# VectorE takes picks and slots of the third batch ahead of five maxima in the last joined round

**Profile.** The page is one execution under the profiler, slowest core; times in us unless marked ns, Lnnn a source line. Parts: engine busy times, 40 slices in busy tenths (PEclk is TensorE's granted clock), DMA queues, the critical chain, the costliest instruction groups (busy, mean ns, idle before and its releaser), DMA issues.

```text
span 307.3 us, 6965 instructions
## 1 busy us (share of the span) xinstructions
PE 271.3 (88%) x2076; PEld 200.6 (65%) x2076; DVE 203.0 (66%) x621; ACT 158.8 (52%) x462; POOL 158.2 (51%) x154
## 2 busy tenths in 40 slices
PE   6999999898997899697846889999999999999980
PEld 2567477466774577376523468888888887778870
DVE  4388776678767885873362166677676779980196
ACT  4438188435864298353523256666666665780000
POOL 1720000002555455556777777688887888888000
PEclk9599999999999999997995899999999999999996
DMA  6890299999999994997295549998999989666953
GB/s 209 273 325 7 54 309 332 340 385 302 267 270 289 318 257 138 313 342 204 96 310 200 158 131 265 212 193 154 162 152 189 164 156 147 71 75 76 286 180 102
DMA packets 63657, 64.61 MB, mean 210 GB/s; under 512 B 5069, under 2 KB 60562, under 8 KB 63632
## 3 DMA queue, kind: packets, MB, share of 16 engines
q1 hardware_dynamic: 52928, 49.07, 56.4%
q0 software_dynamic: 10704, 15.24, 26.3%
HBM read 35.93 MB, written 28.84 MB: 211 GB/s over the span
## 4 chain that ended last, share of the span: by engine, by line
PE 54%; DVE 16%; DMA 9%; issue 8%; ACT 7%; POOL 4%; SPq 1%; DVEq 0%; ACTq 0%; POOLq 0%
PE bank L1274 10%; PE bank L1288 7%; PE bank L950 4%; PE bank L1265 4%; POOL slot_rows L609 3%; PE bank L1056 3%; DMA sum<-stage 2%; DVE rmax L1417 2%; PE bank L962 2%; DMA arena<-sum 2%; PE bank L1026 2%; PE bank L981 2%; PE bank L1024 2%; PE bank L1282 2%; PE bank L978 2%
## 5 line engine op out<-in xcount | busy, mean ns | idle before, releaser
L600 POOL DMA_INDIRECT slot_rows<-stage x48 | 48.3, 1006 | 33.4 <-issue 5.8
L1274 PE MATMUL bank<-arena,stage 128*128 (+1 forms) x256 | 53.0, 329 | 0.0
L634 POOL DMA_INDIRECT sum<-kz,stage x26 | 40.2, 1547 | 10.6 <-issue 7.4
L1274 PEld LDWEIGHTS bank<-arena,stage 128*128 128x128 f32 x256 | 40.2, 190 | 0.9 <-issue 0.2
L1288 PE MATMUL bank<-arena,stage 96*128 (+1 forms) x128 | 40.3, 397 | 0.0
L851 ACT ACTIVATE stage<-bank 128x256 f32<-128x256 f32 x64 | 24.6, 384 | 23.6 <-PE bank L1265 23.2
L1417 DVE TENSOR_REDUCE rmax<-bank 128x2 f32<-128x512 f32 (+1 forms) x48 | 30.7, 684 | 4.6 <-PE bank L981 4.1
L1612 DVE SCALAR_TENSOR_TENSOR stage<-stage,bank 128x96 f32<-128x96 f32 x64 | 16.2, 253 | 21.9 <-ACT stage L861 21.0
L589 POOL COPY stage<-slot_idx 128x16 uint32<-128x16 uint32 x2 | 0.4, 198 | 57.7 <-DVE slot_idx L1501 57.7
L634 POOL DMA_INDIRECT sum<-stage x17 | 26.3, 1546 | 6.2 <-issue 3.7
L950 PE MATMUL bank<-arena 128*128 128x512 f32 (+1 forms) x64 | 25.6, 524 | 3.0 <-ACT arena L664 2.9
(11 more groups left out here) (200 smaller groups left out, 587.1 us busy)
## 6 DMA issues: line engine op xcount, KB each, us to landing
slot_rows<-zero_row SPq DMA_DIRECT2D x8, 1040.0 KB, 12.1
stage<-slot_rows SPq DMA_DIRECT2D x64, 130.0 KB
arena<-in_gate_up SPq DMA_DIRECT2D x10, 768.0 KB, 12.9
arena<-in_down SPq DMA_DIRECT2D x5, 768.0 KB, 14.5
sum<-zero_row SPq DMA_DIRECT2D x3, 1152.0 KB, 12.8
arena<-sum SPq DMA_DIRECT2D x12, 256.0 KB, 6.4
arena<-in_gate_up SPq DMA_DIRECT2D x2, 864.0 KB, 6.8
arena<-in_wmod SPq DMA_DIRECT2D x1, 1024.0 KB, 6.4
```

Of the source, the lines that this page charges most:

```text
L600: pool.indirect_dma_start(slot_rows, bass.IndirectOffsetOnAxis(ap=idx[:, t, k:k + 1], axis=0), src[:, t, :], None, bounds_check=last_slot, ...
L634: pool.indirect_dma_start(sums[a], where, ye_ring[e % RING], None, compute_op=ALU.add).then_inc(added[a], 16)
L1274: last = mm(bank[2 + q % 2][:, 0:GU + 1], xeT[:, q % 2, k * CAP:(k + 1) * CAP], expert_w[:, s - 1, k * (GU + 1):(k + 1) * (GU + 1)], start ...
```

**Timings so far.**

- median of 3 runs: 310.37 us (309.44 to 310.72)
- profiled execution, its span: 309.11 us, 307.3 us
- busy: PE, DVE, ACT, POOL: 271.3, 203.0, 158.8, 158.2 us
- chain that ended last: PE 54%, DVE 16%, DMA 9%, issue 8%, ACT 7%, POOL 4%
- scatters of the first three batches (L600): 48, 1006 ns each
- scatters of the fourth batch (L609): 16, 975 ns each

**Computes.**

```python
h = layernorm(x) * (1 + ca) + sa
x = x + ga * attention(h)                    # 16 heads of 16, causal
h = layernorm(x) * (1 + cb) + sb
probs = softmax(h.reshape(-1, H) @ router_weight.T)          # 64 experts
topw, topi = top_k(probs, 8);  topw = topw / topw.sum(-1)
pos = (rank of each pick in its expert, in token order) - 1
xe = zeros(E, 128, H).at[topi, pos].set(h repeated 8 times, mode='drop')
ye = down(silu(g) * u)                       # g, u = split(xe @ gate_up)
x = x + gb * (sum over the 8 picks of valid * ye[topi, pos] * topw)
```

**Change tried.** In the last joined round the output projection of the third batch signals after each tile (`p_o_front`, `p_o`), each tile into a bank of its own, and VectorE makes the residual and its statistics tile by tile. Picks and slots of the third batch stand before the maxima 7 to 11 (picks stood behind maximum 8, slots behind maximum 9). TensorE has the router ahead of chunk 8 and the ranks right behind chunk 9; chunks 10 and 11 move behind the values. In all rounds the reciprocal of the sums comes after the slots' maximum. On GpSimd the third batch's scatters wait for no steps, and two waits of the second batch's scatters are gone.

```diff
-            def beside_last_attention(n):
...
-                elif n == 14:
+                elif n == 14 and b < B - 3:
                     pool.wait_ge(v_sel, it)
-                elif n == 15:
+                elif n == 15 and b < B - 3:
                     pool.wait_ge(v_max, 12 * it + 10)
...
                             beside(b, K * t + k)
-                        elif b == B - 2:
-                            beside_last_attention(K * t + k)
...
-            def o_proj(ts, n, alt):
+            def o_proj(ts, n, alt, signal=p_o):
...
-                last.then_inc(p_o, 1)
+                last.then_inc(signal, 1)
...
-                o_proj(ALL, it, 0)
+                o_proj((0,), it, 0, p_o_front)
+                o_proj((1,), it, 1)
                 scores_for_max(it, 2, 5, b)
                 keep_warm(6)
                 scores_for_max(it, 5, 7, b)
                 h2_transposes(b, ALL, it, 0)
                 scores_for_max(it, 7, 8, b)
                 last_neg_transposes(0)
+                router(ALL, it, 0)
                 scores_for_max(it, 8, 9, b)
-                router(ALL, it, 0)
                 pe.wait_ge(a_negT, B)
                 last_scores(0)
                 last_scores(1)
                 rows_transposes(ALL, 0)
-                scores_for_max(it, 9, 11, b)
+                scores_for_max(it, 9, 10, b)
+                ranks(ALL, it, 0)
                 last_scores(2)
                 last_values(0, 0)
                 last_scores(3)
-                ranks(ALL, it, 0)
                 last_values(0, 1)
+                scores_for_max(it, 10, 11, b)
+                last_values(0, 2)
                 scores_for_max(it, 11, 12, b)
-                last_values(0, 2)
                 last_values(0, 3)
...
+            def residual_by_tile(b, n):
+
+                dve.wait_ge(s_mb, 48)
+                for t, done, count in ((0, p_o_front, 1), (1, p_o, n)):
+                    dve.wait_ge(done, count)
+                    xt = x_sb[:, TPB * b + t, :]
+                    link(V.tensor_tensor(r2[:, t, :], back_bank("o", t)[:, t * H:(t + 1) * H], gaB[:, b, :], ALU.mult))
+                    link(V.tensor_tensor(xt, xt, r2[:, t, :], ALU.add))
+                    link(V.bn_stats(stats[:, t, :], xt))
+                for t in ALL:
+                    link(V.bn_aggr(mv2[:, t, :], stats[:, t, :]))
+                V.tensor_scalar(rs2[:, 0, :], mv2[:, :, 1], EPS, None, ALU.add).then_inc(v_x2, 1)
...
             def slots(b, ts, n, alt):
 
                 a = tiles(ts)
-                dve.wait_ge(a_sum, TPB * b + ts[-1] + 1)
-                link(V.reciprocal(rows_of(b)[:, a, H + 1], sum8[:, a]))
                 dve.wait_ge(p_cum, n)
...
                 for t in ts:
                     link(V.max(code8[:, t, :], code[:, 0, t, :]))
+                dve.wait_ge(a_sum, TPB * b + ts[-1] + 1)
+                link(V.reciprocal(rows_of(b)[:, a, H + 1], sum8[:, a]))
...
+            def last_joined_round():
...
+                maxima(it, 0, 2)
+                residual_by_tile(b, it)
+                maxima(it, 2, 3)
+                finish_rstd(ALL, it)
                 maxima(it, 3, 4)
-                if not more:
-                    split_maxima(it, (0,))
-                maxima(it, 4, 9)
+                split_maxima(it, (0,))
+                maxima(it, 4, 7)
                 picks(b, ALL, it, 0)
...
-                    maxima(it, 9, 10)
-                    slots(b, ALL, it, 0)
-                    maxima(it, 10, 12)
-                    split_maxima(it, (1,))
+                slots(b, ALL, it, 0)
+                maxima(it, 7, 12)
+                split_maxima(it, (1,))
```

More of the change, by code:

```diff
@@ L260, in adaln_moe_program @@
         p_o = sem("o_proj_done")
+        p_o_front = sem("first_tile_of_third_batch_projected")
         v_x2 = sem("x2_variance")
@@ L538, in _ @@
             pool.wait_ge(s_fill, 16 * (8 + NACC))
-            def beside_last_attention(n):
[L541 to L549, removed]
-                elif n == 14:
-                    pool.wait_ge(p_o, B + 1)
             def beside(b, n):
@@ L1546, in _, with one_round @@
             refine(rs1[:, :, 2 * TPB:])
-            def one_round(it, more):
+            def one_round(it):
                 b = it - 1
@@ L1553, in one_round @@
                 low(it, 1)
-                if more:
-                    normalise(it + 1)
+                normalise(it + 1)
                 q_copy(it, 0)
@@ L1562, in one_round @@
                 finish_rstd(ALL, it)
+                maxima(it, 3, 9)
+                picks(b, ALL, it, 0)
+                maxima(it, 9, 12)
+                split_maxima(it)
+                slots(b, ALL, it, 0)
+            def last_joined_round():
+                it, b = B - 1, B - 2
+                rope_tile(it, 0)
+                rope_tile(it, 1)
+                low(it, 0)
+                low(it, 1)
+                q_copy(it, 0)
+                attention_out(b, ALL, (4, 5))
+                q_copy(it, 1)
+                maxima(it, 0, 2)
+                residual_by_tile(b, it)
+                maxima(it, 2, 3)
+                finish_rstd(ALL, it)
                 maxima(it, 3, 4)
-                if not more:
-                    split_maxima(it, (0,))
-                maxima(it, 4, 9)
+                split_maxima(it, (0,))
+                maxima(it, 4, 7)
                 picks(b, ALL, it, 0)
-                if more:
-                    maxima(it, 9, 12)
-                    split_maxima(it)
-                    slots(b, ALL, it, 0)
-                else:
-                    maxima(it, 9, 10)
-                    slots(b, ALL, it, 0)
-                    maxima(it, 10, 12)
-                    split_maxima(it, (1,))
+                slots(b, ALL, it, 0)
+                maxima(it, 7, 12)
+                split_maxima(it, (1,))
             with dve.Fori(1, B - 1) as it:
                 clear()
-                one_round(it, True)
+                one_round(it)
             clear()
-            one_round(B - 1, False)
+            last_joined_round()
             clear()
```

**After the run.** The kernel now needs 1.1% less time.

The changed kernel took 307.45 us (median of 30 runs, 303.28 to 312.32), the kernel before 309.57 us beside it (median of 30, 307.50 to 316.18); the ratio is 0.9893 with a 95% interval of 0.9868 to 0.9919. Each ratio here takes, of either kernel, only the runs within about 1.5% of its own fastest (18 of these 30, and 25 of the 30 before), which favours the kernel with the wider spread. Over all 30 the medians are 2.12 us apart, 0.7%. The profiled execution of the changed kernel took 309.55 us, above its median, for a reason ahead of the change: TensorE's granted clock was 0.50 from 24 to 32 us, where it was 1.00 in the trace of before, and the last joined round begins 2.62 us later. The joined rounds ahead of it take the same time in both: VectorE's first copies of q are 33.4 us apart from round to round, with the reciprocal in either place.

A forecast was written before the change was run, and what follows sets the result against it. GpSimd's scatter queue and the fourth batch's attention and router chain meet at tile 7; with the queue 3.5 us earlier, tile 7's slots bind. Taking 1.5 us off 310.37 gave 308.9 us, range 307.7 to 310.4.

The forecast's parts named there:

- the third batch's slots would come 2.5 us earlier: Third batch, VectorE: earlier statistics, fewer maxima ahead and earlier ranks were to bring its slots 2.5 us earlier.
- the statistics of the residual: Third batch, VectorE: residual by tile, not after the whole projection (1.55 us wait), was to give statistics some 0.9 us earlier.
- the ranks' wait: Ahead of the third batch's slots: the 1.23 us wait for ranks, expected to come up earlier in TensorE's order.
- the waits in the queue: GpSimd, between 138.87 and 148.75: spread waits among the third batch's scatters, said to cost 0.96 us.
- the queue would be ready 3.5 us earlier: GpSimd's scatter queue: earlier slots and removed waits gain about 3.5 us, making it ready before tile 7.
- tile 7's slots would then bind: Fourth batch: slots, not GpSimd's queue, set the last ten scatters; second split and tile 7 about 0.6 us earlier, at 165.8.
- The way to the other side: Ranks stay at 136.49, five maxima (3.07 us) delay the split, tile 7 1.8 us later: 311.2 us; slower given 0.08.
- I take 1.5 us off 310.37: Whole kernel: final step, subtracting 1.5 us from the starting time 310.37, with experts and sums following the earlier scatters.
- the start of tile 7's scatters: GpSimd, last ten scatters: start at 166.1 to 166.6, 1.3 to 1.8 us earlier, 0.3 to 0.8 us behind the slots.

**Why the prediction was right in its mechanism and wrong in its size.**

Times here are counted from VectorE's first copy of q in the last joined round.

**Main cause.** The kernel is faster because the last ten scatters of the fourth batch, which wait for tile 7's slots (eight of tile 7, two of tile 6), start earlier, and with them the experts and the sums. In the kernel before GpSimd's queue set that start: 22 scatters at 1.28 us each, from the third batch's slots on, could not be through before tile 7's slots were ready. The change starts this queue 2.51 us earlier and takes its waits out, so that now tile 7's slots set the start. That is worth 1.22 us where TensorE's clock is cut to 1.2 GHz behind the second split of the maxima, the step of VectorE from which the fourth batch's attention goes on (50.31 against 49.09). It is worth 2.0 us where the clock is not cut. There the changed kernel, with five matmuls that nothing reads put into a wait of TensorE, had tile 7's first scatter at 47.61; the kernel before, with eight such matmuls and its scatters freed of their waits, had it at 49.60, although its slots were done at 47.67. The old order thus makes no use of a fast chain, the new one does. The time follows this start: in the ten traces of the two kernels and their variants the time from the first copy of q to the end is 184.77 us where tile 7's first scatter came at 47.61, 186.66 to 188.00 us where it came at 48.38 to 49.60, and 189.68 to 189.90 us where it came at 50.31 to 51.14.

**What the prediction had right.** It said the third batch's slots would come 2.5 us earlier: 2.51. (On the way a new wait of 0.92 us for the router's scores, ahead of the picks, was not in its sum; the statistics of the residual came 0.7 us earlier and not 0.9, and the ranks' wait shrank from 1.23 to 0.51 us. That the total came out so close is in part luck.) It put the waits in the queue at 0.96 us: the sixteen scatters now take 19.19 us from first to last and before took 20.11, so 0.92. It said the queue would be ready 3.5 us earlier: the sixteenth scatter starts at 37.93 instead of 41.36, 3.43. It said that tile 7's slots would then bind, 0.6 us earlier than before: GpSimd waits 1.42 us for them, and they are 0.52 us earlier. The Trainium skill's page Perfetto Trace Analysis, section "DMA Instruction — SWDGE (GPSIMD)", says that a GpSimd DMA ends in the profile when its descriptors are written and not when the data have moved. The trace agrees: the last scatter's row has 0.98 us, and its rows are in HBM 2.22 us after its start. In the kernel before these were 0.97 and 2.60 us, so 1.23 us of what is gained at the landing come from the start and 0.38 us from a shorter way to HBM, which no run here explains.

**The way to the other side did not come.** It was that the ranks stay where they were, the five maxima behind the slots delay the second split, and tile 7 comes 1.8 us later. The ranks came 2.74 us earlier (first step of the slots at 16.13 instead of 18.87), with TensorE making them right behind chunk 9, and the split came 0.82 us earlier in spite of the five maxima.

**The step that failed** is the last one, "I take 1.5 us off 310.37", and both of its terms were off. The 310.37 is the median of three runs of the kernel before; thirty runs gave 309.57, so 0.80 us of the miss were in the starting value. The 1.5 us were 0.62 too few: the medians are 2.12 us apart. With 309.57 to start from, the same 1.5 us would have given 308.07, and 307.45 would have been well inside a range as wide; as it is, it lies 0.25 us under the range.

The 1.5 us carried the start of tile 7's scatters in one trace (1.3 to 1.8 us earlier, measured 1.22) over to the time of every execution. Two things vary that it took as fixed. The chain from the second split to tile 7's slots is 26.7 us in the changed kernel's trace with the clock cut and 25.2 us in the one with the five matmuls, without the cut; before, the queue hid that difference, now it goes into the time, so that the gain at the scatters is 1.2 to 2.0 us. And behind the last scatter the first pair of traces differs once more, by 1.28 us in the read of the sums (6.64 and 5.36 us), which cannot be put down to the change. Which of these makes the 2.12 us of the runs stays open: no run but the profiled one of each kernel shows where its clock was cut, and the changed kernel with the five matmuls had the same ratio to before, 0.9893 (6 runs, 0.9827 to 0.9959), as without them.

**Which part does it.** By the traces: with the residual made for both tiles at once, tile 7's first scatter came at 48.38 with the clock full behind the split, against 47.61, so making it by tile is worth about 0.8 us there. With picks and slots behind the maxima again it came at 49.37 against 49.09 with the clock cut: 0.3 us, as the slack is in the chain then. At full clock, with the old order, the queue would hold it at about 48.8, an estimate from that kernel's first scatter of the third batch at 20.71 and 22 scatters of 1.28 us, so the early picks and slots would be worth about 1.2 us only there. With the scatters tied to the attention's steps again, the sixteenth of the third batch started at 41.03 instead of 37.93, so 3.1 of the 3.4 us were lost; most of it is a wait of 2.17 us for the second split, which now stands behind the five maxima.

By the times, with the residual at once the ratio to before was 0.9959 and with the ties back 0.9963, against 0.9893 for the whole change, but with picks and slots late it was 0.9904. So the runs show no loss from putting picks and slots back behind the maxima. The intervals are 0.5 to 1.1% wide and overlap in all these cases. Freeing the scatters alone brought no gain in the times either: 312.40 us and, with the eight matmuls, 312.09 us, against 309.59 us. Its trace with the matmuls, though, takes 187.41 us from the first copy of q to the end, as the changed kernel's with the clock cut (187.36), so that what the freeing gives by itself is not settled.

**What to carry to other kernels.**

When two chains meet, ask which of them the clock can shorten: a queue of equal steps that binds hides every gain on the other side, and lifting it gives more where the clock is full (here 2.0 us at the scatters) than where it is cut (1.2). A price read from one trace of a stretch at half clock is one of two prices; look at the granted clock of the stretch before it is taken as the length of a chain. A tie of one engine's work to another's steps should be checked again when the order around it changes, for here, in one trace, the ties take back 3.1 of the 3.4 us that the queue had gained. And the value that a prediction starts from is a term like the others: the median of three runs lay 0.80 us above that of thirty, more than the 0.62 us by which the gain was missed.

**What the hardware showed that was not expected.**

- The same wait of TensorE was followed by a cut clock in one execution and by a full one in another. Ahead of the second transpose of the maxima it waited 1.37 us both in the changed kernel and in the one with its last ten scatters held. Behind it the granted clock was 0.52 over 3.5 us in the first and 1.00 in the second, and tile 7's slots were 1.32 us apart. The Trainium skill's page TensorE: Matmul & The Clock Gate, section "Part 1: The HAM clock gate (the "warmup" mystery)", says that the array's clock is passed at full or half rate by how busy the engine has been. The traces agree on the two levels, 1.2 and 2.4 GHz, and no run here shows what decides between two executions with the same wait.
- With matmuls that nothing reads in that wait the clock was full behind it in all three traces (1.00 from 142.60 to 150 us in the kernel before with eight of them); without them it was cut there in four traces and full in three. That is not enough to show that the matmuls hold it up. The kernel before with the eight matmuls had its cuts elsewhere: 0.57 from 131 to 135 us and 0.55 from 156 to 159 us.
- Memsets in GpSimd's queue ahead of a scatter cost less than their length: 1.22 us of memsets, from 164.04 to 165.26, put the scatter 1.61 us behind the slots where 0.79 us is usual, so that they cost 0.8 us. The first of them started 0.12 us behind the slots, where a scatter started 0.79 us behind them.
- The read of the sums near the end took 5.36 to 6.64 us in nine traces, and this spread is as large as the gain at the scatters.
